# Turning the attention's exponentials by transposing transfers, in a four-layer graph kernel on one core

## The diff under test

ScalarE now copies `ex` to f16 in query order (`exs_hi`), and VectorE subtracts that copy from `ex` for the low half (`exs_lo`). SyncE turns each half, 128 x 512 elements, into `pTs` with one transposing transfer, eight a group, after the stacking transfers of the same group. TensorE has no `probT` step any more, `head_out` waits for the transfers of its graph, and the two PSUM banks of the attention pass from one score tile to the next without the turned tiles between them. SyncE's loop is written out for all groups, and the orders of all four engines are new.

```diff
-NO_TILE = ("ln", "ln_out", "mix1", "mix2", "edge_soft", "elu", "base")
+NO_TILE = ("ln", "ln_out", "mix1", "mix2", "edge_soft", "elu", "base", "probT")
 MERGE = {
-    "pe": "tateoaetalllaooletoolettoteeoletealeatlaaeooltaoteattoteaalotaeoalttaoaeae",
-    "act": "laeatolleaeteotoltalotetteoooletelealaaoeltteattaetoolotataaolaaeaatoeoaet",
-    "dve": "altoalealettoleooteteolttoeelatateelatlelaoaolttoeoaaoettataaoaetaletaeoao",
-    "pool": "laoetatotoeoaaaaaetaateelttoelalaleattaelalaooaaetleloteoottetotlteeoltoeo",
+    "pe": "tllatoataealetolooetletoeoteloetealeaoataloetalaotetottaaoatteoeoaeelatlaa",
+    "act": "llaeeataoelttolaoetolteettooleotelteaaaolteaaootoelettalaaatooeteeoaaaltta",
+    "dve": "altaelatloetooletetoteloeletaaeeatltooeotaalotlaaooletataaeoeattolatetaeoa",
+    "pool": "aaltlaaltaeoateoaelttlaaetttloloaeaeoeatatoaeaaaloeolteetotootetootelleeto",
 }
+        exs = hilo("exs", [P, 4, HC * N])
+        pT_hi, pT_lo = ([sig(n + str(b), 2, 16) for b in range(GB)] for n in ("pT_hi", "pT_lo"))
 # SyncE
+            def turn(g):
+                for k in range(2 * GB):
+                    b, half_ = k // 2, k % 2
+                    for part, made, done in ((0, exs_hi, pT_hi), (1, exs_lo, pT_lo)):
+                        wait(sp, made, g, k + 1)
+                        wait_old(sp, o_f, g, 1, b + 1)
+                        sp.dma_start_transpose(pTs[part][:, b % 2, half_ * HC:(half_ + 1) * HC, :],
+                                               exs[part][:, k % 4, :]).then_inc(done[b].sem, 16)
                     stack(n.back(3))
+                    turn(n.back(3))
-            for number in range(LEAD):
-                body(0, number)
-            with sp.Fori(0, (NG - LEAD) // 2 - 1) as pair:
-                body(pair, LEAD)
-                body(pair, LEAD + 1)
-            for number in range(NG - 2, NG + 4):
+            for number in range(NG + 4):
                 body(0, number)
 # TensorE
-                elif step == "probT":
-                    wait(pe, ex_f, g, k + 1)
-                    for j in range(HC):
-                        r = pe.transpose(t[:, j * N:(j + 1) * N], ex[:, k % 4, j * N:(j + 1) * N], ident[:, :])
                 elif step == "head_out":
-                    wait(pe, pT_hi, g, 2 * k + 2)
+                    wait(pe, pT_hi[k], g, 2)
...
-                    wait(pe, pT_lo, g, 2 * k + 2)
+                    wait(pe, pT_lo[k], g, 2)
 # ScalarE
                 elif step == "score":
                     wait(act, nmax_f, g, k + 1)
+                    wait_old(act, exs_lo, g, 1, k + 1)
...
                 elif step == "probT":
-                    scaled(pTs[0][:, b % 2, half_ * HC:(half_ + 1) * HC, :], cut(t, HC), 1.0).then_inc(pT_hi.sem, 1)
+                    wait(act, ex_f, g, k + 1)
+                    wait_old(act, pT_hi[b], g, 1, 2)
+                    act.activation(exs[0][:, k % 4, :], ex[:, k % 4, :], ACT.Copy).then_inc(exs_hi.sem, 1)
 # VectorE
                 elif step == "probT":
-                    wait(dve, pT_hi, g, k + 1)
-                    hs = slice(half_ * HC, (half_ + 1) * HC)
-                    low(pTs[1][:, b % 2, hs, :], cut(t, HC), 1.0, pTs[0][:, b % 2, hs, :]).then_inc(pT_lo.sem, 1)
+                    wait(dve, exs_hi, g, k + 1)
+                    wait_old(dve, pT_lo[b], g, 1, 2)
+                    dve.tensor_tensor(exs[1][:, k % 4, :], ex[:, k % 4, :], exs[0][:, k % 4, :], ALU.subtract)\
+                        .then_inc(exs_lo.sem, 1)
```

More of the change, by code:

```diff
@@ L260, in build @@
         stacked = sig("stacked", 6 * HC, 16)
-        sm_f, nmax_f, ex_f, pT_hi, pT_lo = (sig(n, 2 * GB) for n in ("sm_f", "nmax_f", "ex_f", "pT_hi", "pT_lo"))
+        sm_f, nmax_f, ex_f, exs_hi, exs_lo = (sig(n, 2 * GB) for n in ("sm_f", "nmax_f", "ex_f", "exs_hi", "exs_lo"))
+        pT_hi, pT_lo = ([sig(n + str(b), 2, 16) for b in range(GB)] for n in ("pT_hi", "pT_lo"))
         rinv_f, o_f = sig("rinv_f", GB), sig("o_f", GB)
@@ L283, in build @@
         for s in range(2 * GB):
-            FREED["score", s], FREED["probT", s] = (sm_f, s + 1), (pT_lo, s + 1)
+            FREED["score", s] = (sm_f, s + 1)
         def tile(name, k):
```

## What the kernel has to compute

```python
x = _layernorm(x + gated_recurrent_graph_layer(x, adj))      # three iterations
x = _layernorm(x + linear_attention(x, adj))
x = _layernorm(x + masked_attention(x, adj))                 # the change is here
x = _layernorm(x + graph_attention(x, adj))

def masked_attention(x, attn_mask):
    b, n, d = x.shape                                        # 64, 128, 256
    hd = d // H                                              # H = 8, hd = 32
    qkv = (x @ w_qkv).reshape(b, n, 3, H, hd).transpose(2, 0, 3, 1, 4)
    q, k, v = (qkv[0], qkv[1], qkv[2])
    attn = jnp.einsum('bhnd,bhmd->bhnm', q, k) * hd ** -0.5
    attn = jnp.where(attn_mask[None, None] == 0, -jnp.inf, attn)
    attn = jax.nn.softmax(attn, axis=-1)
    o = jnp.einsum('bhnm,bhmd->bhnd', attn, v).transpose(0, 2, 1, 3).reshape(b, n, d)
    o = o @ w_proj + b_proj
    ...
    return o + ln
```

## Baseline

| | before |
|---|---|
| time, median of 3 (lowest to highest) | 1634.89 us (1628.61 to 1637.86) |
| the profiled execution: time, span | 1628.53 us, 1626.4 us |
| TensorE matmul busy | 1426.5 us (88%), 14113 instructions |
| TensorE weight load busy | 1204.1 us (74%) |
| VectorE busy | 1347.9 us (83%), 3035 instructions |
| ScalarE busy | 1032.2 us (63%), 2895 instructions |
| GpSimd busy | 800.1 us (49%), 743 instructions |
| mean granted TensorE clock | 0.965 |
| transfers, share of 16 DMA engines | 12.1% on the queue of the program |

### Its profile

One profiled execution on the slowest core, in us unless ns is written; L12 is line 12 of the kernel. 1 busy time (PEld: TensorE's weight loads), 2 busy tenths in 40 slices (PEclk: granted clock), 3 DMA queues, 4 the chain that ended last, 5 costly groups with the idle time before them and its releaser, 6 DMA issues. The chain is left out here.

```text
span 1626.4 us, 39770 instructions
## 1 busy us (share of the span) xinstructions
PE 1426.5 (88%) x14113; PEld 1204.1 (74%) x14113; DVE 1347.9 (83%) x3035; ACT 1032.2 (63%) x2895; POOL 800.1 (49%) x743
## 2 busy tenths in 40 slices
PE   4898999999999999999999999999999999997652
PEld 3787777778778777887788777877877788775431
DVE  4356888889888988898889888988898889888664
ACT  3456776666667766666777666667776666665431
POOL 1343555555545555555455555554555555544212
PEclk9999999999999999999999999999999999998765
DMA  5001011111110111111101111111011111000000
GB/s 154 14 21 27 20 40 40 40 40 35 32 31 23 40 40 40 40 35 32 34 20 40 40 40 40 34 32 32 23 40 40 40 40 34 26 22 20 27 26 13
DMA packets 93045, 57.32 MB, mean 35 GB/s; under 512 B 15601, under 2 KB 91889, under 8 KB 92913
## 3 DMA queue, kind: packets, MB, share of 16 engines
q1 hardware_dynamic: 92912, 55.31, 12.1%
HBM read 21.70 MB, written 8.39 MB: 18 GB/s over the span
## 5 line engine op out<-in xcount | busy, mean ns | idle before, releaser
L477 POOL TENSOR_TENSOR rstd<-vareps,half 128x2 f32<-128x2 f32 x160 | 134.8, 842 | 295.3 <-DVE vareps L1018 292.2
L882 ACT ACTIVATE ex<-sm,nmax 128x128 f32<-128x128 f32 x512 | 199.0, 395 | 6.1 <-DVE nmax L1080 5.1
L1078 DVE TENSOR_TENSOR sm<-ST,no_edge 128x512 f32<-128x512 f32 x128 | 87.7, 685 | 36.3 <-PE ST L722 36.3
L726 PE MATMUL ST<-ident,ex 128*128 128x128 f32 x512 | 83.6, 288 | 31.2 <-ACT ex L882 26.4
L882 ACT ACTIVATION_READ_ACCUMULATOR ex<-sm,nmax 128x1 f32 x512 | 98.8, 193 | 0.0
L726 PEld LDWEIGHTS ST<-ident,ex 128*128 128x128 f32 x512 | 57.4, 145 | 49.1 <-DVE sm L1078 28.8
L1080 DVE TENSOR_REDUCE nmax<-sm 128x4 f32<-128x512 f32 x128 | 87.8, 686 | 4.4
L919 DVE SCALAR_TENSOR_TENSOR pTs_lo<-ST,pTs_hi 128x512 f16<-128x512 f32 x128 | 84.9, 683 | 7.1 <-ACT pTs_hi L784 7.1
L462 POOL TENSOR_TENSOR rhTs_e_lo<-rh_e,rhTs_e_hi 128x512 f16<-128x512 f32 x48 | 63.4, 1320 | 54.0 <-ACT rhTs_e_hi L833 54.0
L466 POOL TENSOR_TENSOR cand_o<-cand_o,hT_o 128x512 f32<-128x512 f32 x48 | 61.1, 1272 | 57.2 <-ACT cand_o L843 57.2
L466 POOL TENSOR_TENSOR cand_e<-cand_e,hT_e 128x512 f32<-128x512 f32 x48 | 61.1, 1272 | 56.0 <-ACT cand_e L843 56.0
(11 more groups left out here) (328 smaller groups left out, 5707.0 us busy)
## 6 DMA issues: line engine op xcount, KB each, us to landing
qst<-q2s_hi SPq DMA_DIRECT2D x256, 32.0 KB, 1.9
kst<-k2s_hi SPq DMA_DIRECT2D x256, 32.0 KB, 1.9
out_x<-y_end SPq DMA_DIRECT2D x32, 256.0 KB, 2.2
x_in_e<-in_x SPq DMA_DIRECT2D x16, 256.0 KB, 3.0
x_keep_e<-in_x SPq DMA_DIRECT2D x16, 256.0 KB, 2.9
x_in_o<-in_x SPq DMA_DIRECT2D x16, 256.0 KB, 2.9
x_keep_o<-in_x SPq DMA_DIRECT2D x16, 256.0 KB, 3.1
qst<-q2s_lo SPq DMA_DIRECT2D x128, 32.0 KB, 1.9
```

The source lines that it names most:

```text
L477: pool.tensor_tensor(rstd[:, k, :], vareps[:, k, :], half[:, 0:GB], ALU.pow)\
L726: r = pe.transpose(t[:, j * N:(j + 1) * N], ex[:, k % 4, j * N:(j + 1) * N], ident[:, :])
L882: r = act.activation(ex[:, k % 4, j * N:(j + 1) * N], sm[:, k % 2, j * N:(j + 1) * N], ACT.Exp, bias=nmax[:, k, j:j + 1], accum_out=rsum[: ...
L1078: dve.tensor_tensor(smv, cut(t, HC), mb, ALU.add).then_inc(sm_f.sem, 1)
```

## Forecast, written ahead of the run

TensorE was taken as bound, then VectorE at 41 us once the turns left; plus 2.5 us loss, the period is 43.5 us, 1.5 less. Over 28 full groups: 1634.9 - 42 = 1593 us, range 1545 to 1700 us.

## Measured

Change in run time: +8.9%.

| | before | after |
|---|---|---|
| time, median | 1632.67 us (1628.61 to 1637.86, 4 runs) | 1778.86 us (1771.2 to 1784.34, 4 runs) |
| profiled execution: span | 1626.4 us | 1780.0 us |
| TensorE matmul busy | 1426.5 us, 14113 instructions | 1435.4 us, 13601 instructions |
| VectorE busy | 1347.9 us | 1316.5 us |
| mean granted TensorE clock | 0.965 | 0.909 |

The changed kernel takes 1.0886 times as long, 95% interval 1.0843 to 1.0929: 146 us more, 4.6 us for each of the 32 groups.

What follows compares the result with a forecast made beforehand.

Steps and rivals of the forecast that it cites:

- the first limit: Mid-run, all five stages full: TensorE busiest, VectorE 1.4 us behind; without turns TensorE falls to about 39.8 us, period to 43.5.
- VectorE and ScalarE keep their work: Low-half subtraction on VectorE takes 685 ns against 683, so its 41.0 us a group stay; ScalarE's copy stays too.
- A transposing transfer takes 2 to 3 us: On SyncE's queue, eight transfers of 128 KB a group take 16 to 24 us of the queue in 45.
- the last lands some 2 us later than TensorE's turn did: Before the head outputs: a delay of some 2 us, which the new orders can fill with other streams' work.
- The other side: SyncE's queue: eight 6 us transfers in series take 48 us, giving about 1720 us; slower by over 0.5% had chance 0.34.
- a microsecond or so: One group's attention chain, already filling most of a period, would stretch the period this much at 4 to 5 us a transfer.

## Looking back

### Why the prediction was wrong

The forecast was 1593 us, 2.6% less than the 1634.9 us it started from; measured were 1779 us, 8.9% more than before. The main cause is the wait for the transposing transfers, in a loop that had no room for it. In the changed kernel, with the same transfers issued but not waited for, the time fell from 1778.9 to 1707.9 us: the wait is 71 of the 146 us. With the engines' orders of before it is far more: 1844.6 us with the wait and 1680.4 us without, 164 us. Taking the rest away step by step, the kernel before being at 1629.9 to 1632.7 us in all these runs: going back to the old orders where nothing is waited for took 28 us (1707.9 to 1680.4 us), leaving out the transfers and the engines' waits on them 23 us (1657.5 us), and 25 us stayed with neither turns nor transfers. The new orders, which put other work in front of the head outputs, gain 66 us where the transfers are waited for (1844.6 to 1778.9 us), so the shares hold for this order of steps only.

- *TensorE, busy 42.3 to 42.5 of 45 us, is the first limit, so taking 2.6 us of turns a group off it shortens the period.* This step failed. With the turns taken away and no transfer in their place, in the old orders, the kernel took 1657.5 us, 1.5% more than before, and the period was 47.8 instead of 46.4 us. (The forecast read a period as 45 us, which changes its sum little.) TensorE was busy, but the spared time came back as waits. It idled 60.1 us over the run for the last layer's exponentials, which it had waited 3.5 us for; its listed waits rose from 26 to 47 us in a stretch of 400 us, and its clock was granted at 0.97 there instead of 1.00 on average. TensorE's program starts the next group's attention right behind the end of this one's, and that loop took the whole 46.4 us, 17.6 of them in the stacking transfers. That this loop answers one for one was seen with the old orders, where 5.0 us less of waiting in it took 5.2 us off the period. That it already set the period before the change is inferred from this, as none of its older stretches was cut.
- *VectorE and ScalarE keep their work.* Right within a few per cent: the subtraction took 695 ns against 683, the copy 619 ns against 584.
- *A transposing transfer takes 2 to 3 us, and the last lands some 2 us later than TensorE's turn did, which the new orders can fill.* The first half is right, 2.3 to 2.4 us to landing. The second failed. It left out that SyncE is held 1.2 us by each issue and that the last two steps of a group queue four of them. From the last exponentials to the high products it took 6.1 us instead of 1.9, and the low products waited once more. Leaving out the low halves' transfers, with the waits on them, took 132 us off the kernel with the old orders (1844.6 to 1712.4 us). The orders filled only part: TensorE idled 70 us for the high halves over the run.
- *The other side comes only if a transfer takes 6 us and eight fill the queue.* The forecast gave 0.34 to a slower kernel, but by the wrong mechanism: the median landing was as short as forecast, and the DMA engines were busy 0.22 to 0.24 on average in the middle. The forecast had also said that a transfer of 4 to 5 us would stretch the chain by "a microsecond or so". With 2.3 to 2.4 us and the issues in front, the way to the head outputs was 4.1 us longer, and the loop grew by 5.1 us.
- *Nothing was said of the clock falling.* Before, TensorE had the full 2.4 GHz throughout the middle. After, it was granted 0.93 on average from 400 to 1200 us; at two levels, that is an estimated 14% of the time at 1.2 GHz. Filling the wait ahead of the second head output with idle matmuls took 21 us off (1778.9 to 1758.3 us), net of what the filling itself cost.
- *Nothing was said of side effects on VectorE.* With eight transfers a group VectorE sat idle 1.1 us a group at its loop's turn, and leaving them out with the waits on them gave 23 us. With four transfers a group this idle time was already gone, and with it the wait that VectorE's loop had on the low halves' transfers. Whether these transfers or that wait is the cause stays open.

Still open are also 19 us: with no transfers, no turns and the clock full through the middle, the kernel took 1650.8 us against 1632.0 before.

### What to carry to other kernels

In a pipeline of streams with fixed orders, follow one group once round, from its first step to the same step of the next group, before trusting busy shares: an engine at 94% may still have its time returned as waits when work is taken off it. An operation moved to a queue costs its issues one behind another and its landing on that path, not only its throughput. Put a transfer in place of an engine's step only where the loop has slack of that length. Here 5.0 us of waiting more or less moved the period by 5.2 us, and new orders paid back 66 of the 215 us that the transfers cost with the old ones.

### What the runs showed of the hardware

- TensorE's clock can fall behind several short waits and stay up behind one longer one. In the kernel without turns and transfers, four one-microsecond windows around the second head output with TensorE busy 0.52, 0.48, 0.36 and 0.56 (waits of 1.0, 0.6 and 0.5 us) were followed by some 3 us at half the clock. In the kernel before, one wait of 2.3 us (up to 969.61 us of its span) left the clock at 1.00.
- Useless matmuls in TensorE's waits, 23.7 us of busy time in 400, raised the granted clock in the middle from 0.97 to 1.00 and made that kernel 7 us faster (1657.5 to 1650.8 us).
- A transposing transfer of 128 x 512 f16 from SBUF to SBUF holds SyncE 1.22 us (median; at least 1.19, in the changed kernel in single cases up to 2.6 us) and lands 2.3 to 2.4 us after its issue began. A plain one of 32 KB holds it 0.6 us.
- VectorE idled 1.8 to 2.5 us once per turn of its loop, with no releaser in the profile, in the five kernels whose VectorE loop waits for the low halves' transfers, and in none of the five others, one of which issues four transposing transfers a group. With the idle time went 41 to 47 packets on an instruction queue in 800 us, against 4 or none. The cause was not isolated.
